# Retention of tiles 0 and 1 begun in the last attention slots, decays and front pieces in another order, squares summed ahead of the head scaling

## The edit

- In slots 12 and 13 of the last attention tile TensorE makes queries, keys and values of retention tiles 0 and 1, between the third and the fourth group of transposes. In slot 14 it turns the rotated queries and keys of tile 0 and makes the gate of tiles 0 and 1, and in slot 15 it turns those of tile 1. VectorE rotates in slots 12 and 13, and ScalarE copies out in slots 13 to 15. They use other PSUM banks than the later tiles do.
- The expert weights of the first two blocks are loaded and split during the last tile.
- After the attention the order is: queries, keys, values of tile 2; tokens of the last front; scores of pair 0; then all four decays of pair 0 together; the pipeline then begins with step 3.
- The front pieces of the last tile on TensorE stand at steps 3, 4 and 6 and use the second half of another bank.
- The scores of the second pair stand behind the queries and keys of tile 4.
- VectorE sums the squares of tile s-3 at step s, ahead of the head scaling of tile s-4. Before, it summed those of tile s-4 and scaled the same tile later in the same step. GpSimd takes the roots for tile s-3 ahead of the row roots of tile s-5.

```diff
@@ tensor, last attention tile
                             turn(i, u, 2)
                             if hh < 4:
                                 scores(i, hh, c)
+                            if u >= 12:
+                                rest.tensor_early(pe, u)
                             turn(i, u, 3)
@@ scalar
+                        if last and u == SLOTS - 1:
+                            rest.rotated_out(act, 0)
                         turned_out(i, u, 0 if n < ENDS else 2)
...
+                        if last and u >= 13:
+                            rest.scalar_early(act, u)
...
+                rest.gate_out(act, 0)
+                rest.scalar(act)
@@ vector
+                        if last and u >= 12:
+                            rest.vector_early(dve, u)
...
                 def last_front(step):
-                    if step == 0:
+                    if step == 2:
                         tokens_out(LASTI, bank_x)
+                    elif step == 3:
                         front_dve(dve, LASTI, 0)
                         front_dve(dve, LASTI, 1)
-                    elif step == 2:
+                    elif step == 4:
                         front_dve(dve, LASTI, 2)
-                    elif step == 3:
+                    elif step == 5:
                         front_dve(dve, LASTI, 3)
@@ retention_and_experts
+    bank_r = [bank_s[0], bank_s[1]] + [bank_a[t % 2] for t in range(2, TILES)]
+    bank_rv = [bank_s[2][:, 0:C], bank_o[:, 0:C]] + [bank_v[:, 0:C]] * (TILES - 2)
+    bank_gate = [bank_s[2]] + [bank_j[0]] * (TILES // 2 - 1)
+    FRONT_AT = {3: 0, 4: 1, 6: 2}
...
+    def tensor_early(pe, u):
+
+        if u == 12:
+            pe.wait_ge(s_ld, 16 * 8)
+            pe.wait_ge(s_ttr, 32 * B)
+        if u in (12, 13):
+            queries_keys(pe, u - 12)
+            ret_v_proj(pe, u - 12)
+        else:
+            rotated_turned(pe, u - 14)
+        if u == 14:
+            need(pe, "rv_ready", 0)
+            pair_gate(pe, 0)
+
+    def vector_early(dve, u):
+        if u in (12, 13):
+            rotate(dve, u - 12)
...
-        for step in range(STEPS):
+        for step in range(3, STEPS):
@@ tensor(pe, front)
-        steps((5, head_turned), (1, pair_scores), (0, queries_keys), (3, ret_values), (0, ret_v_proj), (1, pair_gate),
-              (0, front), (0, rotated_turned), (5, out_proj), (7, logits), (6, normed_turned), (10, early_up), (11, early_down))
+        queries_keys(pe, 2)
+        ret_v_proj(pe, 2)
+        front()
+        pair_scores(1)
+        rotated_turned(pe, 2)
+        steps((5, head_turned), (1, lambda t: pair_scores(t) if t != 3 else None), (0, partial(queries_keys, pe)),
+              (1, lambda t: pair_scores(t) if t == 3 else None), (3, ret_values), (0, partial(ret_v_proj, pe)),
+              (1, partial(pair_gate, pe)), (0, partial(front_visit, pe)), (0, partial(rotated_turned, pe)), (5, out_proj), (7, logits), (6, normed_turned), (10, early_up), (11, early_down))
@@ vector(dve, front)
-        steps((2, decay_rest), (4, square_sums), (11, early_product), (5, gated), (11, early_low), (1, decay_first), (6, normed),
-              (0, rotate), (0, front), (4, head_normed), (3, head_sums), (3, centred), (5, residual), (5, moments))
+        rotate(dve, 2)
+        front(2)
+        pair_decay(1, (0, 2, 1, 3))
+        front(3)
+        later = lambda t: front(t) if t > 3 else None
+        steps((2, decay_rest), (11, early_product), (5, gated), (11, early_low), (1, decay_first), (6, normed),
+              (0, partial(rotate, dve)), (3, head_sums), (3, centred), (5, residual), (3, square_sums), (4, head_normed),
+              (5, moments), (0, later))
@@ gpsimd(pool, front)
-        for j in range(2):
-            split_weights(pool, j, j, 0)
-        front()
-        steps((4, head_roots), (7, low_part), (5, row_root))
+        steps((7, low_part), (3, head_roots), (5, row_root), (0, front))
```

More of the change, by code:

```diff
@@ L2 @@
 from contextlib import ExitStack
+from functools import partial
 import concourse.bass as bass
@@ L295, in perceiver_program, with front_pe @@
             bulk.close()
-            rest = retention_and_experts(nc, ph, sb, sem, ev, need, hold, bank_s, bank_t, bank_x, bank_c, bank_o, ident_f,
-                                         o_all, group, half_exp, qt_all, wr, wor, gw, gnw, gnb, cost, sint, dec, s_ld, s_xnt,
-                                         w_gu, w_dn, out)
             def o_tile(t):
                 return o_all[:, bass.ds(t, 1), :].rearrange("p t c -> p (t c)")
-            def front_pe(pe, t, step, bank):
+            def front_pe(pe, t, step, bank, at=0):
                 if step == 0:
@@ L311, in front_pe @@
                     for k in range(KC):
-                        mm = pe.matmul(bank[:, 0:C], oqt[:, k, :], wo_qt[:, k, :], start=(k == 0), stop=(k == KC - 1))
+                        mm = pe.matmul(bank[:, at:at + C], oqt[:, k, :], wo_qt[:, k, :], start=(k == 0), stop=(k == KC - 1))
                 else:
@@ L315, in front_pe, with front_act @@
                     for k in range(KC):
-                        mm = pe.transpose(bank[:, k * P:(k + 1) * P], xs[:, k * P:(k + 1) * P], ident_f[:, :])
+                        mm = pe.transpose(bank[:, at + k * P:at + (k + 1) * P], xs[:, k * P:(k + 1) * P], ident_f[:, :])
                 mm.then_inc(s_ft, 1)
-            def front_act(act, t, step, bank):
+            def front_act(act, t, step, bank, at=0):
                 act.wait_ge(s_ft, 3 * t + step + 1)
                 if step == 0:
-                    act.activation(oqt[:, :, :].rearrange("p k n -> p (k n)"), bank[:, :].bitcast(BF16)[:, 0:C], ACT.Copy).then_inc(s_oqt, 1)
+                    act.activation(oqt[:, :, :].rearrange("p k n -> p (k n)"), bank[:, :].bitcast(BF16)[:, 2 * at:2 * at + C], ACT.Copy).then_inc(s_oqt, 1)
                 elif step == 1:
                     hold(act)
-                    act.activation(o_tile(t), bank[:, 0:C], ACT.Identity, scale=fs[:, 1:2]).then_inc(s_y, 1)
+                    act.activation(o_tile(t), bank[:, at:at + C], ACT.Identity, scale=fs[:, 1:2]).then_inc(s_y, 1)
                 else:
@@ L328, in front_act @@
                     hold(act)
-                    act.activation(qt_all[:, :, bass.ds(t * P, P)], bank[:, 0:C].rearrange("p (k n) -> p k n", k=KC),
+                    act.activation(qt_all[:, :, bass.ds(t * P, P)], bank[:, at:at + C].rearrange("p (k n) -> p k n", k=KC),
                                    ACT.Copy).then_inc(s_xnt, 1)
+            rest = retention_and_experts(nc, ph, sb, sem, ev, need, hold, bank_s, bank_t, bank_x, bank_c, bank_o, ident_f,
+                                         o_all, group, half_exp, qt_all, wr, wor, gw, gnw, gnb, cost, sint, dec, s_ld, s_xnt, s_oqt, s_y, s_ttr, front_pe, front_act,
+                                         w_gu, w_dn, out)
             def front_dve(dve, t, part):
@@ L538, in tile @@
                                 split(pool, b + 2, c)
+                        if last and h == 3:
+                            rest.gpsimd_early(pool)
                 def start():
@@ L804, in _, with last_tokens @@
                 pe.wait_ge(s_oc, SLOTS * TILES - 1)
-                def last_front(step):
-                    if step == 0:
[L808 to L811, removed]
-                    elif step == 3:
-                        pe.wait_ge(ev("ret_ready"), 4)
-                        front_pe(pe, LASTI, 2, bank_o)
-                rest.tensor(pe, last_front)
+                def last_tokens():
+                    pe.wait_ge(s_oc, SLOTS * TILES)
+                    tokens(LASTI, bank_x)
+                rest.tensor(pe, last_tokens)
             @blk.scalar
@@ L1088, in last_front @@
                 def last_front(step):
-                    if step == 0:
+                    if step == 2:
                         tokens_out(LASTI, bank_x)
+                    elif step == 3:
                         front_dve(dve, LASTI, 0)
                         front_dve(dve, LASTI, 1)
-                    elif step == 2:
+                    elif step == 4:
                         front_dve(dve, LASTI, 2)
-                    elif step == 3:
+                    elif step == 5:
                         front_dve(dve, LASTI, 3)
                 rest.vector(dve, last_front)
-Rest = namedtuple("Rest", "sync gpsimd tensor scalar vector")
+Rest = namedtuple("Rest", "sync gpsimd tensor scalar vector sync_early gpsimd_early tensor_early scalar_early vector_early rotated_out gate_out")
 def retention_and_experts(nc, ph, sb, sem, ev, need, hold, bank_s, bank_t, bank_x, bank_c, bank_o, ident_f,
-                          o_all, group, half_exp, qt_all, wr, wor, gw, gnw, gnb, cost, sint, dec, s_ld, s_xnt,
-                          w_gu, w_dn, out):
+                          o_all, group, half_exp, qt_all, wr, wor, gw, gnw, gnb, cost, sint, dec, s_ld, s_xnt, s_oqt, s_y, s_ttr,
+                          front_mm, front_copy, w_gu, w_dn, out):
```

(121 more changed lines are left out.)

14 lines of the change are left out of this document (5 added, 9 removed).

## The computation

```
x = x + cross_attention(layernorm(x), ctx[16, 1601, 256], mask)     # 16 heads of 16, int8-rounded q and output projections
x = x + retention(layernorm(x))
x = x + experts(layernorm(x))                                       # shared expert + 16 experts, top 4

retention(X):
    Q, K, V = X @ W_Q, X @ W_K, X @ W_V ; Q, K rotated (xpos: x * cos + rot(x) * sin)
    ret  = (Q @ K.T) * D              # D: decay matrix of each head
    Y    = ret @ V
    Yn   = (Y - mean) / sqrt(var + eps) over each head of 16, * gn_weight + gn_bias
    G    = X @ W_G ; return (G * sigmoid(G) * Yn) @ W_O
```

## Baseline

| | |
|---|---|
| median of 3 runs | 1075.96 us (1072.32 to 1075.99) |
| the profiled execution's own time | 1073.59 us |
| its span | 1071.8 us |
| TensorE matmul busy | 1030.9 us (96%) |
| TensorE weight load busy | 904.5 us |
| VectorE busy | 692.3 us (65%) |
| ScalarE busy | 626.7 us (58%) |
| GpSimd busy | 396.0 us (37%) |
| mean granted TensorE clock | 0.988 |

### Profiler output for the unedited kernel

One profiled execution on the slowest core, in us unless ns is written; L12 is line 12 of the kernel. 1 busy time (PEld: TensorE's weight loads), 2 busy tenths in 40 slices (PEclk: granted clock), 3 DMA queues, 4 the chain that ended last, 5 costly groups with the idle time before them and its releaser, 6 DMA issues. The chain is left out here.

```text
span 1071.8 us, 30223 instructions
## 1 busy us (share of the span) xinstructions
PE 1030.9 (96%) x11810; PEld 904.5 (84%) x11810; DVE 692.3 (65%) x1843; ACT 626.7 (58%) x1230; POOL 396.0 (37%) x424
## 2 busy tenths in 40 slices
PE   6999999999999999999999999998898899999998
PEld 5788898988888898898988889897576778888886
DVE  5767666667666667766767576667567456555555
ACT  4677767776776777677677677667323332222222
POOL 5432515334261432515325152301335425444441
PEclk9999999999999999999999999999998799999999
DMA  7321303123030321303023030202200024333431
GB/s 209 101 63 34 94 2 94 29 72 80 17 99 2 94 68 33 94 3 98 24 72 84 17 93 17 55 2 74 64 2 2 1 49 126 103 103 115 123 105 59
DMA packets 37776, 69.00 MB, mean 64 GB/s; under 512 B 4864, under 2 KB 29184, under 8 KB 37648
## 3 DMA queue, kind: packets, MB, share of 16 engines
q1 hardware_dynamic: 37648, 67.23, 22.9%
HBM read 66.11 MB, written 1.11 MB: 63 GB/s over the span
## 5 line engine op out<-in xcount | busy, mean ns | idle before, releaser
L957 DVE CUSTOM_DVE_ANT_0 probs<-scores,mask 128x384 f32<-128x384 f32 (+1 forms) x384 | 200.1, 571 | 111.6 <-PE attn_out L589 58.0
L618 PE MATMUL turned<-ident_f,probs 128*128 128x128 f32 (+1 forms) x1632 | 229.7, 278 | 6.0 <-DVE probs_t L971 3.3
L826 ACT ACTIVATE probs<-probs,neg_max 128x1601 f32<-128x1601 f32 x128 | 208.2, 1627 | 0.1
L618 PEld LDWEIGHTS turned<-ident_f,probs 128*128 128x128 f32 (+1 forms) x1632 | 179.0, 140 | 19.1 <-DVE probs_t L971 7.3
L835 ACT ACTIVATE probs_t<-turned 128x512 f32<-128x512 f32 (+1 forms) x353 | 155.3, 474 | 16.2 <-PE turned L618 15.3
L1370 PE MATMUL turned<-x_high,wgu_parts 128*128 128x512 f32 x400 | 128.1, 402 | 0.9 <-POOL x_low L1679 0.6
L515 POOL TENSOR_TENSOR out_masked<-out_copied,group 128x512 f32<-128x512 f32 x32 | 33.3, 1041 | 234.5 <-ACT out_copied L842 234.5
L215 POOL TENSOR_TENSOR ctx_parts<-ctx_raw,ctx_parts 128x768 fp32r<-128x768 f32 x64 | 115.3, 1802 | 12.1 <-ACT ctx_parts L889 7.2
L971 DVE COPY probs_t<-turned 128x512 f32<-128x512 f32 x151 | 103.2, 688 | 13.6 <-PE turned L618 9.9
L1637 ACT ACTIVATE acts_high<-gated 128x512 fp32r<-128x512 f32 x50 | 31.6, 632 | 112.0 <-DVE gated L1526 103.2
L1370 PEld LDWEIGHTS turned<-x_high,wgu_parts 128*128 128x128 f32 x400 | 73.4, 193 | 14.9 <-POOL x_low L1679 0.7
(11 more groups left out here) (250 smaller groups left out, 1997.9 us busy)
## 6 DMA issues: line engine op xcount, KB each, us to landing
ctx_raw<-in_ctx_t SPq DMA_DIRECT2D x48, 384.0 KB, 3.7
mask<-in_mask SPq DMA_DIRECT2D x32, 400.2 KB, 6.3
ctx_raw<-in_ctx_t SPq DMA_DIRECT2D x16, 450.0 KB, 3.8
wgu<-in_w_gu SPq DMA_DIRECT2D x25, 256.0 KB, 3.9
combine_rows<-combine_rows SPq DMA_DIRECT2D x20, 256.0 KB, 3.8
wdn<-in_w_dn SPq DMA_DIRECT2D x25, 128.0 KB, 3.9
combine_rows<-combine_rows SPq DMA_DIRECT2D x4, 448.0 KB, 3.9
combine_rows<-combine_rows SPq DMA_DIRECT2D x4, 384.0 KB, 3.7
```

Of the source, the lines that this page charges most:

```text
L618: mm = pe.transpose(bank[0:rows, q * P:(q + 1) * P], sm[(u // 4) % 2][u % 4][:, lt * P:lt * P + rows], ident_f[:, :])
L826: act.activation(sm[m][j][:, :], sm[m][j][:, :], ACT.Exp, bias=nmin[:, m, j:j + 1], scale=-1.0, accum_out=sums[ii % 2][s][:, 4 * m + j:4 * ...
L957: dve.tensor_tensor_reduce(out=sm[m][j][:, CO[c]:CO[c] + CH[c]], in0=bank_4[j][:, 0:CH[c]], in1=mk[s][:, CO[c]:CO[c] + CH[c]], scale=-1.0, ...
```

## A guess before measuring

At the seam TensorE's own list, with short waits, was taken to set the pace. A 7.5 us gain there less 2 us gave about 5.5 to 6 us, towards 1069.5 us, between 1063 and 1076.

## On the chip

Run time stayed within half a per cent, down by 0.41%.

The changed kernel took 1069.99 us (median of 9 runs, 1067.82 to 1071.39), the kernel before 1075.22 us beside it. The ratio is 0.9959 with a 95% interval of 0.9944 to 0.9974: 0.4% faster (the two medians alone give 0.9951). The profiled execution has a span of 1066.9 us against 1071.8.

The account below looks back on a forecast made before the run.

Parts of the forecast that it names:

- The seam: Between attention and retention: moved work partly fills TensorE's waits, first retention values near 769.5 instead of 777.0, gaining 7.5 us.
- The squares: Retention steps: scaling's root wait goes, row root queues; under 1 us gained per late step, 1 us lost in steps 6, 7.
- The forecast's way to the slower side: Root-to-squares cycle takes 2 us more than TensorE's work in five steps, clock falls, 1079 us; slower had chance 0.09.
- The front pieces: Front pieces put behind steps 4 and 5 on VectorE cost 1 to 2 us more.

## Review

### Why the prediction was right in its sum and wrong in two of its terms

The forecast was 1069.5 us, and 1069.99 was measured. That the number came out so close is luck: two errors largely cancelled, a seam that gained more than forecast and an order of squares that cost what had been put at about nothing. The forecast's own sum, 5.5 to 6 us off 1075.96, gives 1070.0 to 1070.5 and not 1069.5. And the likelier of its classes, faster by over 0.5% with a chance of 0.56, did not come: the ratio of 0.9959 lies within 0.5%, which had 0.35.

**The main cause.** The kernel became faster because the start of the retention was filled into the last attention slots. With the squares and the head scaling left in their old order and the rest of the change kept, the kernel took 1065.3 us against 1075.01 (ratio 0.9907, 0.9885 to 0.9929). The new order of squares and scaling then gave back 3.8 us by the traces at the last head turn, where TensorE transposes the scaled heads of the last tile, and 4.7 us by the medians (1069.99 - 1065.3). Alone in the kernel before it made the kernel slower, 1079.04 us against 1075.01 (ratio 1.0034, 1.0022 to 1.0046). The other parts of the change (moved work, expert weights loaded earlier, four decays in a row, front pieces) were measured together only. That the moved work is what gains is read from the traces.

**The seam: right mechanism, size too small.** The forecast had the moved work, 8 us from start to start, fill four waits of 0.51 us in the slots, the attention end near 760 us, and the first retention values start near 769.5 instead of 777.0 us. In the trace the attention ends at 758.8 and the values start at 767.38. The gain is 9.6 us and not 7.5. The moved work did take 8.0 us from start to start, but the slots grew by 4.7 us and not by 6: each filled wait hid about 0.67 us instead of 0.51 (from the start of a slot's transposes to the last group of them, without the new work, 1.37 us where it had been 2.04), and in one slot another 0.5 us went. So the attention ended 1.2 us earlier than forecast. The wait on the decays was 0.22 us, where 1 us had been added, and the scores took 1.1 us, where 1.5 had been added. These three are 2.3 us, and 0.2 us of small terms the other way leave the miss of 2.1 us.

The start of the retention before also had a lower granted clock. This is no part of the miss, as the forecast added up its 769.5 us from records at full clock. The rows of its busy time by stretch (PE, PEld, DVE, ACT, POOL, granted clock, DMA share, GB/s):

```profile
765.00:770.00 5.00, 3.23 (x69) 2.53 (x70) 1.02 (x2) 1.11 (x3) 0.00 (x0) 0.72 0.27 82
770.00:775.00 5.00, 3.91 (x15) 2.12 (x14) 3.59 (x8) 0.95 (x3) 0.00 (x0) 0.94 0.00 0
```

and of the changed kernel:

```profile
765.00:770.00 5.00, 4.78 (x75) 3.39 (x74) 4.36 (x12) 1.11 (x3) 0.00 (x0) 1.00 0.00 0
770.00:775.00 5.00, 5.00 (x58) 3.35 (x58) 3.10 (x7) 2.56 (x7) 0.88 (x2) 1.00 0.01 3
```

Clocks of 0.72 and 0.94 over 5 us each are 1.7 us of full speed lost (5 x 0.28 + 5 x 0.06). TensorE had waited 1.63 us up to 765.57 and 1.20 us up to 767.43 us in the kernel before, and its matmuls from 767.7 us on are at the lower clock. The changed kernel has neither wait, and its clock stays at 1.00. No run separates the clock from the waits. The Trainium skill, page "TensorE: Matmul & The Clock Gate", section "What's actually happening", says that TensorE's clock is halved unless activity releases it, so there are only the levels 1.2 and 2.4 GHz. By that rule 0.72 and 0.94 are means of stretches at either level. The trace agrees: no stretch of 5 us of either kernel shows less than 0.50, and the stretch from 820 to 835 us of the changed kernel stands at exactly 0.50.

**The squares: the named link was there, the price was wrong.** The forecast said that the head scaling no longer waits for GpSimd's root (2.80 us in a late step), but that the row root, now behind the head roots, delays the next layernorm on VectorE; under 1 us gained per late step, 1 us lost in each of steps 6 and 7. The link showed: VectorE's waits for the row root rose from 1.2 to 8.3 us. But the late steps gained nothing in the changed kernel. From the head turn of tile 3 to that of tile 5 it is 13.98 us before (829.71 - 815.73) and 14.04 us after (824.98 - 810.94). The removed wait had reached TensorE, which waited 1.56 us for that scaling at the head turn of tile 5, and 0.58 us for the one before it at tile 4. In the changed kernel it waits 0.75 and 1.58 us at these places: one wait shrank, the other grew, and their sum stayed. With the new order of squares alone the time from tile 3 to tile 7 was 0.7 us shorter than before, the most that any run shows. The step that failed is the reading of what TensorE waits for, and with it the term that had the new order at about nothing, where it cost 3.8 to 4.7 us. With the row root put ahead of the head roots alone, VectorE's waits for it fell back to 1.2 us, TensorE's waits at the head turn stayed at 3.4 and 2.5 us, and the kernel took 1068.79 us (0.9939, 0.9920 to 0.9959), an interval that overlaps the changed kernel's. The forecast's way to the slower side, this cycle setting TensorE's pace in five steps, is thus not what cost the time as the lists stand.

**What was overlooked.** In the new list the head scaling stands behind the residual of an older tile, and the residual waits for the output projection, one of TensorE's last works of the step. So TensorE, at the start of the next step, waits for a scaling whose root had long been ready:

```profile
781.30 0.44 PE L1414 MATMUL kv_proj<-ident_f,retained 128*128 128x128 f32 x2 [1.28 <-DVE retained L1559]
791.53 0.44 PE L1414 MATMUL kv_proj<-ident_f,retained 128*128 128x128 f32 x2 [1.18 <-DVE retained L1559]
801.44 0.44 PE L1414 MATMUL kv_proj<-ident_f,retained 128*128 128x128 f32 x2 [0.96 <-DVE retained L1559]
810.94 0.44 PE L1414 MATMUL turned<-ident_f,retained 128*128 128x128 f32 x2 [0.96 <-DVE retained L1559]
```

That is 4.4 us in four steps of the changed kernel (its timeline of TensorE). With the old order of squares and scaling and all else as changed, the sum was 0.2 us, the clock was 1.00 in both up to 810 us, and the head turn of tile 3 came 4.1 us earlier. At tile 0 there is no residual yet, and there the scaling stands behind the squares, which VectorE waits 0.76 us for. Where only the squares' order was changed the four waits were 1.13, 1.17, 0.96 and 0.96 us, 4.2 us, about the whole loss of 4.0 us. The Trainium skill, page "DVE: scalar operands, raw-bit mode, write accounting and state across instructions", section "Flops that outlive an instruction", says that VectorE's queue is one in-order queue, and the trace agrees: the scaling starts only when the residual and the squares ahead of it are through, 3.12 us of idle time notwithstanding.

Putting the scaling ahead of the head sums took those waits away, but the kernel still took 1069.02 us (0.9936, 0.9912 to 0.9961): the wait for the row root grew to 11.1 us and reached TensorE with 3.8 us, and the profiled execution lost 1.7 us to a lower clock. With the scaling and the row root both moved it took 1068.67 us (0.9941, 0.9925 to 0.9958). It was 2.3 us ahead of the changed kernel at the head turn of tile 2, and about 1 us of that was gone at tile 3, where the granted clock was 0.83 over 10 us against 1.00; nearly all the rest was gone by tile 7, where waits for the head roots had come back. So it is shown that the order of squares and scaling costs some 4 us, and the traces put it at the wait at the head turn, as the lists stand. That undoing that wait gives the loss back was not shown. What holds the rest stays open.

**The front pieces: size slightly low, one of two paths named.** The forecast gave 1 to 2 us for the front pieces put into later steps on VectorE. With the seam and the old order of squares, the time from the head turn of tile 0 to that of tile 2 was 1.8 us longer than before. Half of it is VectorE's: it works on the front from 779.99 to 781.8 us, makes the decays only then, and TensorE waits 0.98 us for them, where it waited for nothing before. The other half is a piece on TensorE itself, 0.44 us long behind a wait of 0.47 us for a bank that it shares with the values, and such a piece ahead of the head turn of tile 0 costs 0.9 us more. The forecast had not named this wait for a bank. All three together are 2.7 us, read from the trace and not timed by a run of their own.

**The sum.** At the head turn of tile 7 the kernel with the old order of squares leads the kernel before by 8.3 us (851.29 - 843.03), and the changed one by 4.4 us. So the seam with the front pieces brought 8.3 us where 7.5 - 1.5 = 6 had been forecast, and the squares cost 3.8 us where the forecast had about 0. The +2.3 and the -3.8 us cancel for the most part.

### What to carry to other kernels

In a software pipeline with in-order engines, write down for each moved instruction what stands ahead of it in its list and what that waits for. An instruction whose own input is ready, put behind one that waits for another engine's late work of the step, can close a loop across the step border and stall that engine (4.4 us of waits in four steps here). A wait that vanishes is a gain only if no other wait takes its place: VectorE's wait of 2.80 us for the root went, but TensorE's waits for the scaling in these two late steps were 2.1 us before and 2.3 us after. And a change that has a good and a bad half should be timed by halves: the two together gave 0.9959, the good half alone 0.9907.

### What the runs showed of the hardware that was not expected

The granted clock is part of the outcome of small changes of order. Of the changed kernel, the 4 of 9 executions with a mean clock of 0.989 took 1067.8 to 1069.4 us and the 5 with 0.985 to 0.987 took 1070.0 to 1071.4 us. Where the clock falls differs between variants. The record of the gate's 8 matmuls in step 5 was 1.89 us in the changed kernel and 3.39 us with the head scaling put back ahead of the head sums. First the line of the changed kernel, then that of the other:

```profile
787.16 1.89 PE L1248 MATMUL scores<-qt_all,values 128*128 128x256 f32 x8
```

```profile
787.41 3.39 PE L1248 MATMUL scores<-qt_all,values 128*128 128x256 f32 x8
```

The stretch of 785 to 790 us had a granted clock of 1.00 in the one and 0.70 in the other, though TensorE was busy for much the same time in the 5 us from 780 us (2.96 and 3.16 us). Its waits there were not quite the same. They were so in the kernel with only the row root put ahead of the head roots: waits of 1.28 us at the head turn and 0.76 us for the decays, and 2.96 us busy from 780 to 785 us, all as in the changed kernel. Yet its clock fell. First the row of the changed kernel, then that of the other (busy time of PE, PEld, DVE, ACT and POOL, granted clock, DMA share, GB/s):

```profile
785.00:790.00 5.00, 5.00 (x64) 4.51 (x60) 2.21 (x6) 1.30 (x4) 0.30 (x1) 1.00 0.00 0
```

```profile
785.00:790.00 5.00, 5.00 (x59) 4.37 (x57) 2.47 (x6) 0.39 (x1) 0.48 (x1) 0.66 0.00 0
```

The Trainium skill, page "TensorE: Matmul & The Clock Gate", section "What's actually happening", calls the number of matmuls that run at the lower clock at the start of a kernel run-variable. What varies here is the middle of the kernel: the nine executions have mean clocks from 0.985 to 0.989. So a rise or fall of 1 to 2 us between two variants of this kernel can't be laid to the order of its instructions without the clock of the same stretch beside it.
